# A mixture-of-experts decoder on one core: every expert on all tokens, or 39 tiles of sorted rows

**Profiler page.** How to read it: one execution, slowest core, us unless ns; L and a number is a source line. 1 busy time by engine, 2 the same in 40 slices (tenths; PEclk the granted TensorE clock), 3 DMA queues, 4 the chain that set the end, 5 groups by cost and what they waited for, 6 DMA issues and landing times. The chain is left out here.

```text
span 2118.3 us, 31066 instructions
## 1 busy us (share of the span) xinstructions
PE 1782.2 (84%) x9935; PEld 982.5 (46%) x9958; DVE 1268.8 (60%) x3981; ACT 1016.8 (48%) x2074; POOL 143.0 (7%) x228
## 2 busy tenths in 40 slices
PE   4177777486599899979999499999999989979997
PEld 2044444254232222247777144544545455656664
DVE  7398886564555566523333686677666745765445
ACT  3188884264025555534333277667566733332221
POOL 2000001100300000000000200000000002330000
PEclk7599998598579999989999699999999998999999
DMA  1533400430000000010000200000000000000000
GB/s 56 83 43 40 45 0 3 70 51 10 0 1 1 2 1 1 1 31 21 17 14 11 80 1 1 1 1 1 1 1 1 1 1 3 1 8 16 23 15 28
DMA packets 46253, 36.27 MB, mean 17 GB/s; under 512 B 11733, under 2 KB 42682, under 8 KB 46138
## 3 DMA queue, kind: packets, MB, share of 16 engines
q1 hardware_dynamic: 46137, 34.80, 9.1%
HBM read 28.86 MB, written 5.77 MB: 16 GB/s over the span
## 5 line engine op out<-in xcount | busy, mean ns | idle before, releaser
L765 DVE TENSOR_REDUCE c_NM<-ps_s 128x1 f32<-128x512 f32 x256 | 168.0, 686 | 124.5 <-PE ps_s L587 124.4
L1780 ACT ACTIVATE d_PT<-ps_t 128x512 f32<-128x512 f32 x256 | 150.6, 589 | 105.4 <-PE ps_t L1696 105.4
L1771 ACT ACTIVATE d_PR<-d_PR,d_NM 128x512 f32<-128x512 f32 x256 | 184.1, 719 | 32.8 <-DVE d_NM L1842 32.8
L2582 DVE SCALAR_TENSOR_TENSOR X<-ps_t,GATE,X 128x128 f32<-128x128 f32 x272 | 76.7, 345 | 185.0 <-PE ps_t L2507 184.9
L587 PE MATMUL ps_s<-c_KG,c_QG 32*128 32x512 f32 x512 | 184.4, 677 | 0.8 <-DVE c_NM L765 0.8
L993 ACT ACTIVATE a_PR<-a_PR,a_NM 128x128 f32<-128x128 f32 (+3 forms) x256 | 130.0, 556 | 78.2 <-DVE a_NM L974 78.2
L1842 DVE CUSTOM_DVE_ANT_0 d_PR<-ps_s,d_BH 128x512 f32<-128x512 f32 x256 | 165.4, 684 | 0.3 <-PE ps_s L1687 0.2
L903 PE MATMUL ps_t<-ident,a_PR 128*128 128x128 f32 x640 | 116.1, 291 | 50.1 <-ACT a_PT L917 37.5
L604 PE MATMUL ps_t<-c_QG,c_KG 32*128 32x512 f32 x340 | 151.3, 637 | 1.3 <-ACT c_PT L707 1.3
L2544 ACT ACTIVATE f_HT<-ps_s,f_BE 128x512 f32<-128x512 f32 x128 | 87.9, 687 | 129.0 <-PE ps_s L2497 128.3
L707 ACT ACTIVATE c_PT<-ps_t 128x512 f32<-128x512 f32 x170 | 98.8, 598 | 101.4 <-PE ps_t L604 61.6
(11 more groups left out here) (339 smaller groups left out, 3140.7 us busy)
## 6 DMA issues: line engine op xcount, KB each, us to landing
QX<-split_parts SPq DMA_DIRECT2D x72, 128.0 KB
KX<-split_parts SPq DMA_DIRECT2D x36, 128.0 KB
f_W<-in_L_ffn_w SPq DMA_DIRECT2D x16, 256.0 KB, 3.1
split_parts<-a_PARTS SPq DMA_DIRECT2D x8, 384.0 KB, 10.4
g_W<-in_L_ffn_w SPq DMA_DIRECT2D x24, 128.0 KB, 2.3
split_parts<-b_PARTS SPq DMA_DIRECT2D x4, 384.0 KB, 10.3
X<-in_x SPq DMA_DIRECT2D x4, 256.0 KB
c_QG<-c_NMT SPq DMA_DIRECT2D x64, 2.0 KB
```

What stands on the lines that cost most here:

```text
L765: nc.vector.tensor_reduce(NM[:, u % 2, j, qt:qt + 1], MBANKS[m % 3], AX.X, ALU.max, negate=True).then_inc(s_max, 1)
L1771: nc.scalar.activation(PR[:, n % RING, e, :], PR[:, n % RING, e, :], ACT.Exp, scale=-1.0, bias=NM[:, n % RING, e:e + 1], accum_out=DEN[:, ...
L1780: nc.scalar.activation(PT[:, g % 2, e, :, qt * P:(qt + 1) * P], c.ps_t[:, e, :].rearrange("p (k q) -> p k q", q=P), ACT.Copy).then_inc(tak ...
```

**Starting point.**

| What | before |
|---|---|
| median of 3 runs | 2119.3 us |
| profiled execution: time, span | one of these runs, 2118.3 us |
| TensorE busy | 1782.2 us (84%) |
| VectorE busy | 1268.8 us (60%) |
| ScalarE busy | 1016.8 us (48%) |
| GpSimd busy | 143.0 us (7%) |
| first expert stage (tag f), products | 941 to 1166 us |
| second expert stage (tag g), products | 1920 to 2105 us |
| mean granted TensorE clock | 0.918 of full |

**Task.**

```python
# first layer, t: 2048 x 128, TOP_K = 2, N_EXPERTS = 8
probs = jax.nn.softmax(t @ w_gate, axis=-1)
tw, ti = lax.top_k(probs, TOP_K)
tw = tw / jnp.sum(tw, axis=-1, keepdims=True)
for e in range(N_EXPERTS):
    we = jnp.sum(jnp.where(ti == e, tw, 0.0), axis=-1)
    h = jax.nn.gelu(t @ w1[e] + b1[e]) @ w2[e] + b2[e]
    out = out + we[:, None] * h
# second layer: the same choice, with
y = jnp.einsum('eth,ehd->etd', jax.nn.silu(h1) * h3, w2)
out = jnp.einsum('etd,te->td', y, cw)
out = out + jax.nn.silu(xf @ sw1) * (xf @ sw3) @ sw2
```

**Modification.**

`gates` and `experts` go, and `sparse_experts` comes in their place. It ranks the experts of each token, counts the tokens of each expert, and gives each of the 4,096 pairs of token and expert a place in a list sorted by expert, where each expert's part is filled up to whole tiles of 128. That makes at most 39 tiles (TILES_E), and all 39 are always run. GpSimd gathers the rows of a tile from a copy of the tokens in DRAM, TensorE transposes them, and the two products run on 128 rows with one expert's weights. All weights lie in a table W in SBUF; for each tile VectorE loads the number of the expert into a register and copies its weights to WT, from which TensorE reads. GpSimd scatters the results to DRAM; when all are there they are loaded as BACK, and `finish` adds them to X with their gates. The shared expert of the second layer runs on all tokens, ahead of the tiles and between the steps of the routing; GpSimd makes its product of the two halves and adds its result to X.

In the order of the new file, with the parts left out that compute ranks, counts, gates and constants:

```diff
+class Picks:
+
+
+    def __init__(self, c, tag, ctx):
+        self.c = c
+        self.GC = c.sb(f"{tag}_GC", [P, TOPK, NT], F32, ctx)
+        self.BACK = (c.CTX, c.sb(f"{tag}_BACK", [P, NT, P], F32, ctx))
+
+    def add(self, dve, b, chain):
+
+        nc, c = self.c.nc, self.c
+        for k in range(TOPK):
+            for i in range(QT):
+                n = b * QT + i
+                x = c.X[:, n, :]
+                chain.inc(nc.vector.scalar_tensor_tensor(x, self.BACK[k][:, n, :], self.GC[:, k, n:n + 1], x,
+                                                         ALU.mult, ALU.add))
+            chain.wait(dve)
...
+            @block.sync
+            def _(sp):
+                sp.dma_start(WG[:, :], wg).then_inc(s_wg, 16)
+                for k in range(TOPK):
+                    for b in range(B):
+                        sp.dma_start(rows_of[k * TOK + b * S:k * TOK + (b + 1) * S, :].rearrange("(n p) d -> p n d", p=P),
+                                     ROWS[:, b * QT:(b + 1) * QT, :]).then_inc(s_rows, 16)
...
+                for i in range(STORED):
+                    sp.wait_ge(s_put[i], 16 * len(range(i, TILES_E, STORED)))
+                for b in range(B):
+                    for k in range(TOPK):
+                        sp.dma_start(picks.BACK[k][:, b * QT:(b + 1) * QT, :],
+                                     picked[k * TOK + b * S:k * TOK + (b + 1) * S, :].rearrange("(n p) d -> p n d", p=P))\
+                            .then_inc(s_back, 16)
+                sp.wait_ge(s_back, 16 * B * TOPK)
...
+                pool.wait_ge(s_rows, 16 * B * TOPK)
+                pool.wait_ge(s_list, 1)
...
+                def get(k):
+                    if k >= AHEAD:
+                        pool.wait_ge(s_turned, k - AHEAD + 1)
+                    nc.gpsimd.indirect_dma_start(out=G[:, k % AHEAD, :], out_offset=None, in_=rows_of[:, :],
+                                                 in_offset=bass.IndirectOffsetOnAxis(ap=FROMI[:, k:k + 1], axis=0))\
+                        .then_inc(s_got[k % AHEAD], 16)
+
+                def put(k):
+                    pool.wait_ge(s_out, k + 1)
+                    nc.gpsimd.indirect_dma_start(out=picked[:, :],
+                                                 out_offset=bass.IndirectOffsetOnAxis(ap=TOI[:, k:k + 1], axis=0),
+                                                 in_=OUT[:, k % STORED, :], in_offset=None).then_inc(s_put[k % STORED], 16)
+
+                for k in range(TILES_E + LAG):
+                    if k < TILES_E:
+                        get(k)
+                    if k >= LAG:
+                        put(k - LAG)
...
+                if gated:
+                    shared_first(0)
+                pe.wait_ge(s_sel, 1)
+                pe.wait_ge(s_const, 11)
+                nc.tensor.matmul(c.ps_v[:, 0:(NT + 1) * NE], rt.BEFORE[:, :], SEL[:, :, :].rearrange("p n e -> p (n e)"),
+                                 start=True, stop=False)
+                for n in range(NT):
+                    mm = nc.tensor.matmul(c.ps_v[:, (n + 1) * NE:(NT + 1) * NE], rt.ALL[:, :],
+                                          SEL[:, n:n + 1, :].broadcast_to([P, NT - n, NE]), start=False, stop=(n == NT - 1))
+                mm.then_inc(s_before, 1)
+                if gated:
+                    shared_first(1)
+                    shared_second(0)
+                    shared_first(2)
+                    shared_second(1)
+                for j in range(J):
+                    if j == 0:
+                        pe.wait_ge(s_hot, 1)
+                    mm = nc.tensor.matmul(c.ps_f[:, 0:3 * TILES_E], OHL[:, j, :], OHR[:, j, :, :].rearrange("p v k -> p (v k)"),
+                                          start=(j == 0), stop=(j == J - 1))
+                mm.then_inc(s_where, 1)
+                if gated:
+                    shared_first(3)
+                    shared_second(2)
+                    shared_second(3)
+
+                def turn(k):
+                    if k == 0:
+                        pe.wait_ge(s_list, 1)
+                    pe.wait_ge(s_got[k % AHEAD], 16 * (k // AHEAD + 1))
+                    if k >= 2:
+                        pe.wait_ge(s_xs, k - 1)
+                    nc.tensor.transpose(turn_bank(k), G[:, k % AHEAD, :], c.ident[:, :]).then_inc(s_turned, 1)
...
+                def first(k):
+                    pe.wait_ge(s_xs, k + 1)
+                    pe.wait_ge(s_wt, k + 1)
+                    if k >= 3:
+                        pe.wait_ge(s_hidden if gated else s_act, k - 2)
...
+                    n = PER // P
+                    for ch in range(n):
+                        mm = nc.tensor.matmul(c.ps_s[:, k % 3, ch * P:(ch + 1) * P], WT[:, k % 3, ch * P:(ch + 1) * P],
+                                              XS[:, k % 3, :], start=True, stop=True)
+                    mm.then_inc(s_first, 1)
+
+                def second(k):
+                    pe.wait_ge(s_hidden if gated else s_act, k + 1)
+                    if k >= 2:
+                        pe.wait_ge(s_out, k - 1)
...
+                    for ch in range(CH):
+                        mm = nc.tensor.matmul(c.ps_t[:, k % 2, 0:P], HT[:, k % 3, ch, :],
+                                              WT[:, k % 3, O2 + ch * P:O2 + (ch + 1) * P], start=(ch == 0), stop=(ch == CH - 1))
                     mm.then_inc(s_second, 1)
...
+                turn(0)
+                turn(1)
+                first(0)
+                for k in range(TILES_E):
+                    if k + 2 < TILES_E:
+                        turn(k + 2)
+                    if k + 1 < TILES_E:
+                        first(k + 1)
+                    second(k)
...
+                    def turned_out(k):
+                        act.wait_ge(s_turned, k + 1)
+                        if k >= 3:
+                            act.wait_ge(s_first, k - 2)
+                        nc.scalar.activation(XS[:, k % 3, :], turn_bank(k), ACT.Copy).then_inc(s_xs, 1)
+
+                    def hide(k):
+                        act.wait_ge(s_first, k + 1)
+                        if k >= 2:
+                            act.wait_ge(s_hidden, k - 1)
+                        nc.scalar.activation(GT[:, k % 2, :, :].rearrange("p c n -> p (c n)"), c.ps_s[:, k % 3, 0:hid],
+                                             ACT.Silu).then_inc(s_act, 1)
...
+                    for k in range(TILES_E):
+                        act.wait_ge(s_first, k + 1)
+                        if k >= 3:
+                            act.wait_ge(s_second, k - 2)
+                        for ch in range(CH):
+                            ins = nc.scalar.activation(HT[:, k % 3, ch, :], c.ps_s[:, k % 3, ch * P:(ch + 1) * P],
+                                                       ACT.Gelu_apprx_tanh, bias=WT[:, k % 3, OB1 + ch:OB1 + ch + 1])
+                        ins.then_inc(s_act, 1)
...
+                high = HL[:, 0, :].rearrange("p (j a) -> p j a", a=1).broadcast_to([P, J, TILES_E])
+                chain.inc(nc.vector.tensor_tensor(
+                    OHR[:, :, 0, :], high, count[:, 0:TILES_E].rearrange("p (a k) -> p a k", a=1).broadcast_to([P, J, TILES_E]),
+                    ALU.is_equal))
+                low = HL[:, 1, :].rearrange("p (j a) -> p j a", a=1).broadcast_to([P, J, P])
+                chain.inc(nc.vector.tensor_tensor(
+                    OHL[:, :, :], low, count[:, :].rearrange("p (a l) -> p a l", a=1).broadcast_to([P, J, P]), ALU.is_equal))
+                dve.wait_ge(s_chain, chain.value() - 1)
+                chain.inc(nc.vector.tensor_tensor(
+                    OHR[:, :, 1, :], OHR[:, :, 0, :],
+                    count[:, 0:J].rearrange("p (j a) -> p j a", a=1).broadcast_to([P, J, TILES_E]), ALU.mult))
+                dve.wait_ge(s_chain, chain.value() - 1)
+                nc.vector.tensor_scalar(OHR[:, :, 2, :], OHR[:, :, 0, :], rt.LANE[:, :], None, ALU.mult).then_inc(s_chain, 1)
+                chain.n += 1
...
+                dve.wait_ge(s_where, 1)
+                chain.inc(nc.vector.tensor_copy(IX[:, :, :], c.ps_f[:, 0:3 * TILES_E].rearrange("p (v k) -> p v k", v=3)))
+                chain.wait(dve)
+                chain.inc(nc.vector.scalar_tensor_tensor(FROM[:, :], IX[:, 1, :], float(P), IX[:, 2, :], ALU.mult, ALU.add))
+                chain.inc(nc.vector.scalar_tensor_tensor(FREE[:, :], IX[:, 0, :], 0.0, rt.SPARE[:, :], ALU.is_equal, ALU.mult))
+                chain.wait(dve)
+                chain.inc(nc.vector.tensor_copy(FROMI[:, :], FROM[:, :]))
+                chain.inc(nc.vector.tensor_tensor(TOI[:, :], FROM[:, :], FREE[:, :], ALU.add))
+                chain.wait(dve)
+                dve.wait_ge(s_who, 1)
+                dve.sem_inc(s_list, 1)
...
+                def weights(k):
+                    if k >= 3:
+                        dve.wait_ge(s_second if gated else s_out, k - 2)
+                    e = dve.value_load(WHOI[0:1, k:k + 1], min_val=0, max_val=NE - 1)
```

(210 more changed lines are left out.)

307 lines of the change are left out of this document (182 added, 125 removed).

**Outcome.** Faster: a run takes 3.7% less time than it did.

The changed kernel takes 2043.8 us, the median of 4 runs (2037.89 to 2048.92), against 2121.1 us before: a ratio of 0.963, 95% interval 0.9607 to 0.9653. The profiled execution is the longest of the four: it took 2048.9 us, with a span of 2047.2 us.

The account below looks back on a forecast made before the run. TensorE bounded both expert stages before; VectorE and GpSimd would bound the tiles after. First stage -54 us and second +3 us, together about -50 us, gave 2,070 us, between 1,995 and 2,150 us.

Parts of the forecast that it names:

- That TensorE would no longer bound: Both expert stages: with 39 tiles of 128 rows out of 128, VectorE and GpSimd bound a tile instead of TensorE.
- The floor given: TensorE's products for one tile: 9 of about 233 ns, 2.1 us, in the first stage; 7, 1.6 us, in the second.
- The price of a tile in either stage: Tile loops: 2.9 and 2.7 us a tile, 113 and 105 us a stage, estimates above TensorE's floor.
- VectorE's copies and GpSimd together: Each tile: VectorE's weight copies (0.75 and 0.55 us), PSUM drains and register load, with GpSimd's unpriced gather and scatter, bound it.
- GpSimd holds up the copies: Tile loops: GpSimd's work may delay VectorE's copies, as one copy of 368 elements took 7.0 us, ten times its size's due.
- The parts in series: Around the tiles: about 30 us of routing and 28 us behind the last tile per stage, plus 25 us shared expert in the second.
- Routing: Ahead of the tiles in each stage: about 30 us, some thirty small dependent operations at 1.2 us per 1,024 elements.
- Last stores, readback and adds: Behind each stage's last tile: about 28 us, with 12 us to read back 2.1 MB and 11 us for 32 gated adds.
- Routing and shared expert of the second stage: Second stage, in series: about 30 us of routing and about 25 us for the dense shared expert.
- The second stage, forecast at +3 us: Second expert stage: -185 + 105 + 30 + 28 + 25 = +3 us, a small loss.
- The way to the other side: Tile loops: gathers and scatters of 2 us serialise with copies, 4 us a tile, kernel near 2,160 us; slower overall 0.32.

**Why the kernel got faster, and where the forecast was off.**

**The cause.** TensorE's dense products, 227 us in the first expert stage and 192 us in the second, nearly without a gap at the full granted clock (0.99 and 1.00), were the time of these stages. With 39 tiles of 128 rows instead of 128 in each stage, the tiles take 115 us in the first and 111 us in the second. What the change puts in series around them (the routing, the readback and the adds, in the second stage the shared expert) takes back 44 and 64 us, so the stages give 68 and 18 us. The measured medians fall by 77 us (2121.1 to 2043.8) and, in a second measurement, by 89 us (2127.3 to 2038.2). With the change made in the first layer alone the kernel took 2056.9 us, 70 us below the 2127.3 us of before; with both it took 2038.2 us, so the second layer's part is 18.7 us.

**That TensorE would no longer bound: right.** Its share of the two loops is 84 of 115 and 71 of 111 us. The floor given, 2.1 and 1.6 us a tile, came from 233 ns for each 128x128x128 product and was near: with the results stored by plain transfers a tile takes 1.99 and 1.55 us, some 5% less, and TensorE is busy for 80.84 of 85.8 us and 63.07 of 68.5 us.

**The price of a tile in either stage, 2.9 and 2.7 us: right in size (2.75 and 2.63 us measured), half right in its reason.** These were guesses above TensorE's floor, without a price for a gather or a scatter, so that they came so near is in part luck. The forecast named VectorE's copies and GpSimd together and left open which of them counts. It is GpSimd: a gather of 0.97 us and a scatter of 1.0 to 1.3 us, each with 0.30 us ahead of it, back to back: 109 of the 115 us and 105 of the 111 us. With the scatter alone replaced by a plain transfer the kernel took 1964.7 us, 74 to 79 us less than the changed kernel's two medians, though every copy was still made. Without the copies and register loads it took 2026.5 us, 12 to 17 us less. The forecast suspected that GpSimd holds up the copies; the other way round was the case, and it is worth only 0.14 to 0.23 us a tile. The copies of the first stage kept their time within 6%: medians of 0.764 us in the changed kernel, 0.810 us with the gathers alone on GpSimd, 0.764 us with no transfer on GpSimd. The copy of 368 elements that took 7.0 us before, from which the suspicion came, ran beside GpSimd filling a tile itself and ended 0.2 us after it (27.55 and 27.34 us); GpSimd issued no transfer then:

```profile
13.44 13.90 POOL L210 MEMSET QX<- 64x8192 bf16 x2
```

What stretched is GpSimd's instruction. The Trainium skill, page "SBUF — State Buffer", section "SBUF: two separate sides", says that GpSimd cannot write descriptors while VectorE runs a float32 copy from SBUF to SBUF, and gives a transfer of about 620 ns that took about 3100 ns beside a copy whose length it does not state. The trace agrees on the effect: a gather of 0.97 us became 1.32 us beside a copy of 0.56 us, and the longest scatter, 1.55 us where 0.97 us is the least, lost less than the 0.76 us of a copy.

**The parts in series: right in kind, too large.** The forecast added 58 us in the first stage and 83 us in the second, the shared expert included; measured were 44 and 64 us. Routing was put at 30 us and cost 25 us: the first gather comes 34 us after the stage's first load, but the dense kernel too needed 9 us to its first product. Last stores, readback and adds were put at 28 us and took 19 us net: the readback of 2.1 MB took 11 us as forecast, but part of the wait behind the products was there before. Routing and shared expert of the second stage were put at 55 us and took 45 us net: the list of rows was ready after 42 us, GpSimd's own products and sums for the shared expert held the first gather for 11 us more, and 8 us stood there before.

**The second stage, forecast at +3 us: wrong in sign.** It gave 18 us. The step that failed is the price of what stands in series, 83 us where 64 us were added. Besides, its dense products were entered as 185 us, a window that began at the first hidden product; from the first matrix product they took 192 us. The tiles took 111 us instead of 105 us. In sum the terms of this stage were 21 us too pessimistic, those of the first 14 us, so that 50 us were forecast where the stages gave 86 us and the medians fell by 77 us. The way to the other side, 2 us for each gather and scatter serialised with the copies, did not come: most take 0.97 to 1.3 us each, and the copies run beside them.

**What to carry to other kernels.**

When sparsity takes work off TensorE, price the new loop by the engine that issues the irregular transfers: here each gather or scatter of 128 rows held GpSimd for about 1.3 us with its issue, and two of them outlasted the products of the tile. Give GpSimd as few transfers as can be, since one for each tile already fits behind TensorE: with the stores plain, a tile took 1.99 and 1.55 us. That kernel leaves out the return to the order of the tokens, so it marks a bound; a kernel with plain stores that still returns the rows was not run. Keep GpSimd free, too, when its first transfer is due: in the second stage its arithmetic for the shared expert held the first gather for 11 us after the list was ready, though no run shows what taking it away would give. Price a whole stage from its first product to the next stage's first product, and enter what is put in series net of the wait that stood there before.

**What was not expected of the hardware.**

GpSimd's indirect transfers are limited here by their issue and not by the data: 128 rows of 512 bytes land 2.6 us after their issue, but the next one starts 1.27 us after it, and the DMA engines were busy for 17% and 18% of the two loops. The Trainium skill, page "DMA: Bandwidth & Descriptors", section "Anatomy of one DMA — SWDGE (gpsimd) path", calls descriptor generation a small, variable part of a fixed 2 us; here GpSimd itself was busy for 0.97 us with each transfer, and that set the loop's time; for such a loop the measurement decides.

While GpSimd worked on SBUF itself, VectorE's operations on SBUF stretched. With two tables as input, a multiply of 64 elements took 1.93 us beside GpSimd's product of 1,024 elements, where the same step of the first stage took 0.23 us, and the one-hot table of 4,096 elements took 6.57 us instead of 4.42 us; with one table and one number for each partition, an operation on 1,248 elements in bf16 took 2.63 us instead of 0.56 us. It works both ways: GpSimd's addition of 512 elements that ran during this table took 5.44 us; a later one, with VectorE free, took 1.27 us. In these rows the later instruction seems to wait for the other to end, rather than to run slower: the multiply ended 0.1 us after GpSimd's product (1871.34 and 1871.26 us), and the addition ended 1.1 us after the table (1882.75 and 1881.63 us), about its own 1.27 us.
